# A Flamingo block with eight experts: where ScalarE and VectorE round and sum the next weights

### Which function is being tuned?

```python
expert_in = expert_in.at[expert_idx, pos_c].add(x_flat * keep[:, None])   # (8, 1024, 512)
hidden = jax.nn.gelu(jnp.einsum('ecd,edf->ecf', expert_in, w1))           # w1 (8, 512, 2048)
expert_out = jnp.einsum('ecf,efd->ecd', hidden, w2)                       # w2 (8, 2048, 512)
y = expert_out[expert_idx, pos_c] * (gate * keep)[:, None]
```

### What was edited?

On ScalarE the high parts of the fourth pair (`w1_hi(e, 3)`) go from ahead of the third pair's results into `up_results(e, 2)`, behind its three copies. The high parts of the next expert's first two w2 pieces go behind `up_results(e + 1, 0)`. On VectorE the low parts of these pieces and the next expert's third set of weight sums go behind `up_results(e + 1, 0)` and `hidden_lo(e + 1, 0)`, the second piece also behind `outputs(e, 1)`. The work itself is the same.

```diff
@@ ScalarE, up_results(e, p)
             act.activation(u2_copy[:, :], psum[:, X_BANK, :], ACT.Copy).then_inc(copied, 1)
-            if p == 1:
-                w1_hi(e, 2)
+            if p in (1, 2):
+                w1_hi(e, p + 1)
             act.wait_ge(c12_ready, n + 1)
...
@@ ScalarE, expert(e, more)
             for p in range(PAIRS):
-                if 0 < p < PAIRS - 2:
+                if 1 < p < PAIRS - 2:
                     w1_hi(e, p + 2)
...
                     if ahead < FC:
                         kept_hi(e, FC + ahead)
                         w2_hi_part(e, FC + ahead)
-                    elif more and ahead < FC + 2:
-                        w2_hi_part(e + 1, ahead - FC)
...
             if more:
                 up_results(e + 1, 0)
+                w2_hi_part(e + 1, 0)
+                w2_hi_part(e + 1, 1)
@@ VectorE, expert(e, more)
                         if low_by_dve(FC + ahead):
                             w2_lo_part(e, FC + ahead)
-                    elif more and ahead < FC + 2:
-                        w2_lo_part(e + 1, ahead - FC)
...
             if more:
-                w1_sums(e + 1, 2)
                 up_results(e + 1, 0)
                 hidden_lo(e + 1, 0)
+                w2_lo_part(e + 1, 0)
+                w1_sums(e + 1, 2)
             outputs(e, 1)
+            if more:
+                w2_lo_part(e + 1, 1)
```

### Where does the old version spend its time?

How to read it: one execution, slowest core, us unless ns; L and a number is a source line. 1 busy time by engine, 2 the same in 40 slices (tenths; PEclk the granted TensorE clock), 3 DMA queues, 4 the chain that set the end, 5 groups by cost and what they waited for, 6 DMA issues and landing times. The chain is left out here.

```text
span 2982.7 us, 47653 instructions
## 1 busy us (share of the span) xinstructions
PE 2875.5 (96%) x14553; PEld 2418.7 (81%) x14553; DVE 1838.0 (62%) x3546; ACT 1547.7 (52%) x4091; POOL 1330.8 (45%) x1268
## 2 busy tenths in 40 slices
PE   7899999999999999999984999999999999999998
PEld 6788888888888888888873888878788887878886
DVE  5567677776677776776755474655647474554733
ACT  4555555555555555555533555555555555555553
POOL 2333333433334333333325646565564746565552
PEclk9999999999999999999996999999999999999999
DMA  8212021111111121111112333332433333333322
GB/s 282 51 57 57 26 75 61 42 56 51 52 58 42 56 67 41 53 49 50 43 43 66 120 114 106 109 130 77 130 110 120 111 107 120 99 117 96 121 75 71
DMA packets 166138, 246.72 MB, mean 83 GB/s; under 512 B 37241, under 2 KB 82529, under 8 KB 165911
## 3 DMA queue, kind: packets, MB, share of 16 engines
q1 hardware_dynamic: 148631, 197.09, 21.0%
q0 software_dynamic: 17408, 48.48, 5.2%
HBM read 186.69 MB, written 60.75 MB: 83 GB/s over the span
## 5 line engine op out<-in xcount | busy, mean ns | idle before, releaser
L1212 POOL TENSOR_TENSOR probs<-exp_scores,inv_sums 128x512 f32<-128x512 f32 (+1 forms) x512 | 349.2, 704 | 821.0 <-PE psum L665 463.4
L32 PE MATMUL psum<-wh,hT 128*128 128x512 f32 x3072 | 714.9, 390 | 0.0
L32 PEld LDWEIGHTS psum<-wh,hT 128*128 128x128 f32 x3072 | 574.6, 188 | 118.9
L32 PE MATMUL psum<-xb,wa 128*128 128x512 f32 x2688 | 628.7, 391 | 25.9 <-POOL xb L1851 9.9
L32 PEld LDWEIGHTS psum<-xb,wa 128*128 128x128 f32 x2688 | 504.2, 188 | 140.5 <-ACT p_copy L1549 14.4
L859 ACT ACTIVATE exp_scores<-psum,neg_max 128x154 f32<-128x154 f32 x1024 | 384.3, 392 | 77.3 <-DVE neg_max L966 75.0
L32 PE MATMUL psum<-wo,attnT 128*128 128x512 f32 x1536 | 414.3, 405 | 1.4 <-DVE attnT L948 1.4
L32 PE MATMUL psum<-xT,wq 128*128 128x512 f32 x1536 | 382.5, 397 | 7.2 <-PEq L105 5.8
L32 PEld LDWEIGHTS psum<-xT,wq 128*128 128x128 f32 x1536 | 288.0, 189 | 76.1 <-issue 6.0
L32 PEld LDWEIGHTS psum<-wo,attnT 128*128 128x128 f32 x1536 | 270.6, 189 | 47.9 <-DVE attnT L948 1.8
L32 PE MATMUL psum<-probsT,values 128*128 128x512 f32 x1152 | 282.3, 399 | 0.3
(11 more groups left out here) (186 smaller groups left out, 4079.4 us busy)
## 6 DMA issues: line engine op xcount, KB each, us to landing
w_raw<-in_L_ffn_w_dram SPq DMA_DIRECT2D x256, 256.0 KB, 2.9
x_in<-in_L_ffn_w_dram SPq DMA_DIRECT2D x64, 512.0 KB, 4.7
x_in<-in_x_dram SPq DMA_DIRECT2D x16, 1024.0 KB, 5.3
partial<-in_x_dram SPq DMA_DIRECT2D x64, 256.0 KB, 2.8
x_dram<-x SPq DMA_DIRECT2D x16, 1024.0 KB, 5.1
out_dram<-x SPq DMA_DIRECT2D x16, 1024.0 KB, 7.2
keys_dram<-stage SPq DMA_DIRECT2D x4, 1232.0 KB, 7.2
keys<-keys_dram SPq DMA_DIRECT2D x32, 154.0 KB, 3.1
```

The source lines that it names most:

```text
L32: ins = pe.matmul(out, stationary(s), moving(m), start=first and n == 0, stop=last and n == len(PASSES) - 1, skip_group_check=added)
L1212: ins = pool.tensor_tensor(probs[:, cols].rearrange("p (h n) -> p h n", n=wide)[:, :, 0:n], exp_scores[:, u % 2, :, first:first + n], inv_ ...
```

### How fast was the old version?

| What | Value |
|---|---|
| median of three runs | 2982.47 us (2982.4 to 2982.93) |
| the profiled execution, its span | 2984.4 us, 2982.7 us |
| TensorE busy | 2875.5 us (96%) |
| VectorE, ScalarE, GpSimd busy | 62%, 52%, 45% |
| window of one expert, 1961 to 2132 us | TensorE busy 169.10 of 171.00 us, granted clock 1.00 |
| TensorE waited for ScalarE's p_copy (line 1549), 1560 us to the end | 8.0 us, 15 times |
| TensorE waited for VectorE's c (line 1737), same stretch | 6.0 us, 7 times |

### What was predicted before the run?

TensorE bounds the kernel, busy 169 us of 171 in one expert's window. Seven boundaries win 7 x 1.76 = 12.3 us and the fourth pair's high parts about nothing, giving 2970.2 us, range 2962.0 to 2973.5 us.

### What happened to the run time?

The kernel needs nearly the same time, 0.4% less.

The changed kernel takes 2970.48 us, median of six runs (2969.64 to 2972.53), against 2982.43 us before (2979.05 to 2985.88): a ratio of 0.996, 95% interval 0.995 to 0.997. The prediction was 2970.2 us.

A forecast was written before the change was run, and what follows sets the result against it.

The forecast's parts named there:

- The boundary's sum: Up projection at the expert boundary: 11.44 us against 9.68 us undisturbed, 1.76 us lost, seven times, 12.3 us to win.
- Both causes at the boundary: Expert boundary: ScalarE's w2 rounding delays its copy; VectorE's w2 low parts (4.62 us) and weight sums delay the adds.
- The stall that moved: Third pair's 1.06 us stall reappears before the fourth pair's copies, because GpSimd's matching work moves later too.
- about nothing: Fourth pair's high parts behind the third pair's copies: the 1.06 us stall only moves, so eight experts gain about nothing.
- its slower case: Later GpSimd work delays gathers and fifth pair's weights: 2 us per pair, 32 us, about 3002 us; slower by over 0.2%: 0.03.

### Why was the prediction right on the time, and the step that missed?

**The main cause.** The kernel is faster because TensorE no longer stalls where one expert's work passes to the next: the first up projection of an expert that follows another takes 9.68 us instead of 11.44 us, at all seven boundaries, 7 x 1.76 = 12.3 us, and the medians differ by 11.95 us (2982.43 to 2970.48 us). With only the boundary part of the change (the w2 pieces and the weight sums moved, the fourth pair's high parts left where they were) the kernel took 2971.22 us against 2982.95 us: the whole gain is there.

**The boundary's sum held.** The prediction read the gain as the difference in length between a disturbed and an undisturbed run of 42 matmuls, not as the idle time that the list of waits gives. That mattered: two waits of 0.31 and 0.84 us, 1.15 us in all, cost 1.76 us, and one of 0.74 us costs 1.04 to 1.06 us. By the idle times alone the boundary would have been worth only 7 x 1.15 = 8.1 us.

**Both causes at the boundary counted, and one bound was not foreseen.** The prediction named ScalarE's w2 pieces for the late copy, and for the late adds VectorE's three w2 low parts together with the weight sums. The copy's part held: the 0.31 us wait for it stayed when only the sums were moved and went when only the w2 pieces were. The late adds came from both: VectorE's first add began 8.44 us after the pair's first matmul before the change, 6.97 us after it with only the sums moved, 7.42 us with only the w2 pieces moved, and 5.74 us with both. With only the sums moved, the wait for VectorE's `c` was gone and the kernel took 2974.51 us against 2982.95 us. With only the w2 pieces moved, 0.43 us of that wait's 0.84 us stayed and the kernel took 2976.91 us against 2982.47 us: the sums could start no sooner, as GpSimd was still reading the one buffer that they go into, and VectorE stood idle for 2.30 us. The prediction did not have this bound; it did not bite, as the change moves the sums too. Each half wins 1.0 to 1.2 us of the 1.76 us (boundary 10.41 and 10.28 us), so they overlap, and only both together win it all.

**The stall that moved: right.** The prediction said that the fourth pair's high parts, placed behind the third pair's copies, free the third pair and bring the same stall back one pair later, because GpSimd's matching work moves along. In the changed kernel the third pair takes 9.68 us and the fourth 10.72 us. With that edit alone the kernel took 2984.76 us against 2982.95 us, no gain. The cause showed when GpSimd's two w2 subtractions were put ahead of the fourth pair's low parts, into its 7.19 us of idle time: VectorE's hidden subtraction in front of the fourth pair fell from 2.48 to 1.37 us, the third, fourth and fifth pairs took 9.68 us, and the stage of the experts, from its first up projection to the last matmul, became 8.97 us shorter than with the change. The kernel took 2964.49 us against 2982.95 us.

**The miss: "about nothing" for the fourth pair's high parts.** Their new place costs a little. The fifth pair takes up to 9.92 us instead of 9.68 us in seven of the eight experts, 1.54 us in all, and the stage of the experts is 1.28 us longer with this edit than without it (1344.56 against 1343.28 us in the traces). The prediction had later GpSimd work reaching the fifth pair only as its slower case, at 2 us per pair; what the runs show is of that kind, at about a tenth of the size. In the trace VectorE's copy of the output indices takes 1.55 to 1.59 us instead of 0.16 us in the same seven experts, beside GpSimd's w2 subtractions, which now come later, and VectorE then works almost without a gap up to the sums for the next weights; in the last expert the copy takes 0.16 us and the fifth pair 9.68 us. That this copy alone sets the delay is likely, but no run changed only that.

**The account.** In the two profiled executions the stage fell from 1357.10 to 1344.56 us, by 12.54 us: 12.3 us at the boundaries, 1.2 us for an issue wait that only the execution before had, less 1.5 us for the fifth pairs make 12.0 us; the other half microsecond is spread over small differences. The medians alone would not have shown the 1.5 us. So the mechanism was right, but that the forecast, 2970.2 us, came within 0.3 us of the median is partly luck: it left out a cost of 1.3 to 1.5 us, and the changed kernel's six runs span 2.9 us.

**Why VectorE waits for GpSimd.** In these traces a VectorE subtraction of two SBUF operands takes 0.68 us alone and up to 2.48 us beside a GpSimd subtraction, while the adds that read one operand from PSUM keep 0.69 to 0.70 us beside GpSimd. The Trainium skill, SBUF — State Buffer, in its section "SBUF: two separate sides", says that a VectorE operation with two SBUF inputs and a GpSimd operation that reads SBUF take turns on a shared port pair, each holding it for its whole length. By that rule, the trace agrees: in the kernel before, the VectorE subtraction below began inside GpSimd's, which ended at 1926.06 us, and ended 0.55 us after it, at 1926.61 us.

```profile
1923.66 2.40 POOL L1851 TENSOR_TENSOR xb<-block_sums,xb 128x1024 fp32r<-128x1024 f32 x1 [3.37 <-ACT xb L1522]
1924.13 2.48 DVE L1752 TENSOR_TENSOR hT<-kept,hT 128x512 fp32r<-128x512 f32 x1 [0.72 <-ACT hT L1580]
```

VectorE's 2.30 us of idle time with only the w2 pieces moved are another thing: there the kernel waits by a signal for GpSimd to be done with the buffer of sums.

### What carries over to other kernels?

Where TensorE is nearly always busy, price a stall by the length of a disturbed block against an undisturbed one: the idle time in the list of waits left out about a third of it here. Moving late work behind an urgent copy helps only if the engines that depend on it do not then collide in front of the next urgent copy; look one step further along each list before counting the gain. And when two engines disturb each other, an idle stretch ahead of a wait is the place for work that does not need what is waited for: GpSimd's 7.19 us took two subtractions and removed what the reorder had only moved.

### What was not expected of the hardware?

VectorE and GpSimd can slow each other instruction by instruction. With the w2 subtractions moved ahead, GpSimd's timeline in front of the third pair shows three of them in 4.60 us, where two took 2.53 us in a stretch of the kernel before without such a collision:

```profile
1975.74 4.60 POOL L1845 TENSOR_TENSOR wh<-w_raw,wh 128x512 fp32r<-128x512 f32 x3
```

In the same stretch three of VectorE's sums took 1.51, 1.52 and 1.51 us instead of 0.41 us each. Neither engine ran through its list first: each finished one instruction in about 1.5 us, as if they took turns. Even the copy of the output indices, 8 values in each of 128 partitions, took 1.57 us in the changed kernel, where it took 0.16 us before:

```profile
2000.61 1.57 DVE L1632 COPY index_out<-slots 128x8 uint32 x1
```
